# Where ScalarE copies the recurrence's turned state in the first layer of a recurrent stack

## The chip, the cores and the metric

One core of one Trainium2 chip. The metric is the device time of one execution of the whole program, in microseconds (us), as the median of three runs.

## The reference, cut to what matters

The reference is a stack of four layers on x of shape (64, 32, 256). The change touches only the first one, which is a recurrent cell over 32 time steps followed by a feed-forward net whose activations are rounded to 8 bits:

```python
def cell(h, x):                                # one time step, h is 64 x 256
    gi = x @ W_ih + b_ih
    gh = h @ W_hh + b_hh
    i_r, i_z, i_n = jnp.split(gi, 3, axis=-1)
    h_r, h_z, h_n = jnp.split(gh, 3, axis=-1)
    r = jax.nn.sigmoid(i_r + h_r)
    z = jax.nn.sigmoid(i_z + h_z)
    n = jnp.tanh(i_n + r * h_n)
    return (1.0 - z) * n + z * h

def bitlinear(x, w):
    return jnp.einsum('btc,oc->bto', _quant_act(x), _quant_weight(w))
h = bitlinear(x, w_gate_up)                    # 256 -> 2 x 1024
a, b = jnp.split(h, 2, axis=-1)
out = bitlinear(jax.nn.silu(a) * b, w_down)    # 1024 -> 256
x = x + out
```

Each time step needs the state of the one before, so the 32 cells are a chain. The feed-forward net of a step needs only that step's state.

## The kernel before, in words

`phase_layer0` (L442) runs the recurrence and the feed-forward net of the first layer together, in rounds. A round g takes two time steps, the even one (step 2g) and the odd one (step 2g + 1), and with them parts of the net for blocks of 128 tokens (two steps of 64 sequences) that are one to five rounds old. There are 16 rounds with recurrence (g = 0 to 15) and 5 more that drain the net. `works(t)` (L437) is true where t is a block from 0 to 15, so the copy of a block that is four rounds old first stands in round 4.

The order on each engine is written out by hand, in `pe_round` (L491), `act_round` (L546) and `dve_round` (L590). Each engine goes through its list in order and waits on semaphores. For a time step this is the chain:

- TensorE: `pe_step` (L396), eight matmuls of the state with W_hh, which complete the gates in PSUM. The part that needs only x was put there ahead of time by `pe_fill` (L375, L378).
- ScalarE: `gru.act`: sigmoid of both gates (L405), 1 - z (L407), and tanh (L409).
- VectorE: `gru.dve`: five products and sums (L414, L416, L417, L420, L423). L414 waits for the sigmoid, L416 releases the tanh, L420 waits for the tanh, L423 writes the new state as rows.
- TensorE: `pe_turn` (L384) transposes the new state into the bank TURN.
- ScalarE: `act_turned` (L401) copies it from PSUM to SBUF. Its semaphore h_ready releases the next `pe_step`.

The rest of a round is the net. TensorE: transposes of the state (L500) and of its rounded values (L525), the gate and up products (L487, once in each half of the round), the transposes of the block's result (L510) and of the block's rounded inner values (L516), and the down product (L535). ScalarE: the sigmoid of the gate (L543, twice), the copy of the result's transposes (L556, 128x256) and of the inner values' transposes (L560, 128x1024), the copy L566, and the first half of the rounding of the inner values (L573, 128x1024). VectorE: L582 and L587 (twice a round), the maximum L619 and what follows from it (L621 to L632), the second half of the rounding (L596, at the start of the next round, which waits for L573), and the state's own rounding (L602 to L611).

In the kernel before, ScalarE has this order in a full round: the copy L401 of the last round's odd step; then L405, L407, L409 of the even step, L543, L556, L560; then L401 of the even step; then L405, L407, L409 of the odd step, L566, L543, L573. On TensorE, L510 and L516 stand between the even step's turn L384 and the odd step's L396, and L535 stands between the odd step's turn and the next even L396.

No DMA of this layer depends on the change: SyncE loads the next layer's weights at the start of the stage, and GpSimd does nothing in it.

Of the kernel before, what the change touches and what calls it, by code (L numbers as in the profile page):

```python
# [64 lines left out]
def wait(eng, sem, value):  # L65

    if not isinstance(value, int) or value > 0:
        eng.wait_ge(sem, value)  # L68
# [368 lines left out]
def works(tile):  # L437

    return not isinstance(tile, int) or 0 <= tile < NSUB


def phase_layer0(nc, m, w, x1T):  # L442
# [7 lines left out]
    gru = gru_parts(nc, m, 0, c, m.x0T)  # L450
# [87 lines left out]
    def act_gate(g, p, j):  # L538
        act = nc.scalar
        act.wait_ge(s.h_deq, g - 1)  # L540
        act.wait_ge(s.gate_done, (g - 2) * 2 + j + 1)
        wait(act, s.hid_done, (g - 2) * 2 + j - 1)
        nc.scalar.activation(gate[:, j * TILE:(j + 1) * TILE], G[:, :], ACT.Sigmoid,  # L543
                             scale=amax[p][:, 4:5]).then_inc(s.gate_sig, 1)

    def act_round(g, p):  # L546
        act = nc.scalar
        if works(g - 1):
            gru.act_turned(act, g * 2 - 1)
        if works(g):  # L550
            gru.act(act, g * 2)
        if works(g - 2):
            act_gate(g, p, 0)
        if works(g - 5):
            act.wait_ge(s.x1_transposed, g - 4)
            nc.scalar.activation(x1T[:, :, bass.ds((g - 5) * P, P)], X1[:, 0:D].rearrange("p (k t) -> p k t", k=KD),  # L556
                                 ACT.Copy).then_inc(s.x1T_copied, 1)
        if works(g - 4):
            act.wait_ge(s.hid_transposed, g - 3)
            nc.scalar.activation(hidT[p].rearrange("p a b -> p (a b)"), HID16[:, 0:F0], ACT.Copy).then_inc(s.hidT_copied, 1)  # L560
        if works(g):
            gru.act_turned(act, g * 2)
            gru.act(act, g * 2 + 1)
        if works(g - 1):
            act.wait_ge(s.hq_transposed, g)
            nc.scalar.activation(qT[(p + 1) % 2].rearrange("p a b -> p (a b)"), HS16[:, 0:D], ACT.Copy).then_inc(s.hqT_copied, 1)  # L566
        if works(g - 2):
            act_gate(g, p, 1)
        if works(g - 3):

            act.wait_ge(s.hid_recip, g - 2)
            wait(act, s.hid_quant, g - 3)
            nc.scalar.activation(hidr, hid[(p + 1) % 2], ACT.Identity, bias=m.round,  # L573
                                 scale=amax2[(p + 1) % 2][:, 2:3]).then_inc(s.hid_rounded, 1)
# [59 lines left out]
    with nc.Block() as block:  # L634
        @block.tensor
        def _(pe):
            pe.wait_ge(m.ld_gru0, 48)
            pe.wait_ge(m.gate_bias_ready, 2)
            gru.pe_fill(pe, 0)
            rounds(pe, pe_round, 5)  # L640

        @block.scalar
        def _(act):
            rounds(act, act_round, 5)

        @block.vector
        def _(dve):
            dve.wait_ge(m.ld_ct, 32)
            rounds(dve, dve_round, 5)

        @block.sync
        def _(sp):
            w_ih = w.L1_cond_W_ih.rearrange("(k p) n -> p k n", p=P)
            sp.dma_start(m.wih[1][:, :, 0:D], w_ih[:, :, 2 * D:]).then_inc(m.ld_gru1, 16)
            sp.dma_start(m.wih[1][:, :, D:], w_ih[:, :, 0:2 * D]).then_inc(m.ld_gru1, 16)
            sp.dma_start(m.whh[1], w.L1_cond_W_hh.rearrange("(k p) n -> p k n", p=P)).then_inc(m.ld_gru1, 16)
# [1951 lines left out]
```

## Time and profile before

| what | value |
|---|---|
| median of three runs | 2194.19 us (2193.82 to 2200.81) |
| the profiled execution's own time | 2199.55 us |
| its span in the trace | 2197.7 us |
| TensorE, share of the span | 84% |
| VectorE, share of the span | 55% |
| ScalarE, share of the span | 34% |
| mean granted clock of TensorE | 0.902 of full speed |

The profiled execution took 1.85 us more than its span, and 5.36 us more than the median. The recurrence of the first layer lies between about 72 us and 268 us of the span; the second layer, with its own recurrence and its own list of ScalarE's work, starts at about 383 us.

### The profile page before, as it was taken

What the parts mean: (1) busy time and instruction counts of PE and PEld (TensorE: products, weight loads), DVE (VectorE), ACT (ScalarE), POOL (GpSimd) and SP (SyncE); (2) the same over time, 40 slices, a digit from 0 to 9 for tenths busy, and PEclk for the clock granted to TensorE, in tenths of its full rate; (3) what the DMA queues carried; (4) which work ended last, traced back from release to release, by engine and by line L of the source; (5) the groups of instructions that cost most, each with busy time, mean ns of one, the idle gap of its engine ahead of it and who ended that gap; (6) DMA issues with size and microseconds to landing.
All of it is one profiled execution on the core that took longest, in us unless ns stands there. A gap on an engine that the chain in (4) does not pass through costs nothing. (4 is left out here: it accounts for less than half of the span.)

```text
span 2197.7 us, 29279 instructions
## 1 busy us (share of the span) xinstructions
PE 1843.4 (84%) x9904; PEld 1282.7 (58%) x9920; DVE 1213.8 (55%) x2717; ACT 747.1 (34%) x1761; POOL 66.0 (3%) x81
## 2 busy tenths in 40 slices
PE   1788789999668988989599999999979935999992
PEld 1333334456437877877286766666634334999991
DVE  6677744456566666766776666666634221333332
ACT  1255511444312434444253444334422211322220
POOL 0000000000000000000000000000000032000005
PEclk7899955999867999999799999999989956999996
DMA  5000000000414211211400000000061031111103
GB/s 149 29 1 1 1 0 16 8 1 1 141 32 156 58 47 37 61 38 29 131 1 1 1 1 0 0 0 1 1 219 49 1 118 53 33 33 33 36 29 120
DMA packets 65378, 91.66 MB, mean 42 GB/s; under 512 B 4866, under 2 KB 44424, under 8 KB 65015
## 3 DMA queue, kind: packets, MB, share of 16 engines
q1 hardware_dynamic: 61682, 81.83, 12.4%
q0 software_dynamic: 3072, 8.39, 1.2%
q8 instruction: 53, 0.87, 0.2%
q10 hardware_dynamic: 532, 0.25, 0.1%
q14 instruction: 39, 0.31, 0.0%
HBM read 73.44 MB, written 17.02 MB: 41 GB/s over the span
## 5 line engine op out<-in xcount | busy, mean ns | idle before, releaser
L1125 PE MATMUL bank<-tail_parts 128*128 128x512 f32 x2592 | 622.4, 398 | 49.0 <-DVE tail_parts L1532 17.3
L1125 PEld LDWEIGHTS bank<-tail_parts 128*128 128x128 f32 x2592 | 487.0, 191 | 164.3 <-issue 46.9
L1116 ACT ACTIVATE tail_parts<-arena 128x512 fp32r<-128x512 f32 (+1 forms) x241 | 125.4, 554 | 177.5 <-DVE arena L1547 138.8
L2394 ACT ACTIVATE arena<-bank,arena 128x128 f32<-128x128 f32 x312 | 89.3, 369 | 210.7 <-PE bank L2368 108.0
L2368 PE MATMUL bank<-arena,tail_experts 128*128 128x128 f32 x1248 | 146.8, 276 | 0.0
L2368 PEld LDWEIGHTS bank<-arena,tail_experts 128*128 128x128 f32 x1248 | 143.7, 193 | 0.1
L1749 PE MATMUL bank<-arena 128*128 128x512 f32 x256 | 126.9, 622 | 8.6 <-DVE arena L1894 8.6
L1823 ACT ACTIVATE arena<-bank 32x128 f32<-32x128 f32 x256 | 68.8, 269 | 163.8 <-PE bank L1775 159.0
L396 PE MATMUL bank<-arena 128*64 128x384 f32 x512 | 98.0, 503 | 29.4 <-ACT arena L401 29.4
L1809 ACT ACTIVATE arena<-bank,arena 128x512 f32<-128x512 f32 x128 | 87.9, 689 | 59.0 <-PE bank L1125 54.1
L2418 DVE COPY tail_experts<-arena 128x2048 f32 x39 | 47.9, 1227 | 108.6 <-PE bank L2368 108.6
L378 PE MATMUL bank<-arena 128*64 128x384 f32 x512 | 99.5, 509 | 0.0
L1116 DVE CAST tail_parts<-arena 128x256 fp32r<-128x256 f32 (+3 forms) x168 | 56.2, 334 | 58.8 <-PE bank L1125 58.8
L1552 DVE TENSOR_TENSOR tail_parts<-arena,tail_parts 128x512 fp32r<-128x512 f32 x80 | 55.4, 692 | 55.9 <-ACT tail_parts L1116 55.9
L1525 DVE TENSOR_TENSOR tail_parts<-arena,tail_parts 128x512 fp32r<-128x512 f32 x81 | 56.1, 692 | 52.4 <-ACT tail_parts L1116 47.8
L2412 DVE COPY tail_experts<-arena 128x1024 f32 x39 | 27.1, 694 | 104.7 <-PE bank L2357 58.6
L1924 DVE STREAM_TRANSPOSE arena<-arena 32x128 f32<-32x128 f32 x256 | 77.5, 303 | 8.4
L2357 PEld LDWEIGHTS bank<-arena,tail_experts 128*128 128x128 f32 x624 | 78.8, 199 | 5.4 <-issue 2.7
L2357 PE MATMUL bank<-arena,tail_experts 128*128 128x128 f32 x624 | 79.6, 283 | 2.8 <-ACT arena L2394 2.3
L783 PE MATMUL bank<-arena 88*88 88x512 bf16 x180 | 77.0, 631 | 1.5 <-DVE arena L792 1.5
L2378 PE MATMUL bank<-arena 128*128 x312 | 77.8, 392 | 0.0
L1738 PE MATMUL bank<-arena 128*128 128x128 f32 x512 | 68.9, 278 | 9.9 <-DVE arena L1924 9.9
(316 smaller groups left out, 2552.7 us busy)
## 6 DMA issues: line engine op xcount, KB each, us to landing
arena<-router_weights SPq DMA_DIRECT2D x32, 512.0 KB, 4.9
arena<-in_L_ffn_W_dram SPq DMA_DIRECT2D x16, 512.0 KB, 11.2
arena<-in_L_ffn_W_dram SPq DMA_DIRECT2D x8, 1024.0 KB
arena<-in_L_cond_qkv_w_dram SPq DMA_DIRECT2D x1, 6144.0 KB, 23.1
slot_inputs<-arena SPq DMA_DIRECT2D x2, 2496.0 KB, 18.1
arena<-slot_inputs SPq DMA_DIRECT2D x39, 128.0 KB, 2.0
slot_outputs<-arena SPq DMA_DIRECT2D x39, 128.0 KB, 1.7
arena<-in_x_dram SPq DMA_DIRECT2D x2, 1024.0 KB, 11.3
```

The costliest lines, as they stand in the source:

```text
L378: nc.tensor.matmul(A[half(c0), 0:3 * P], xT[:, k, step * B:(step + 1) * B], wih[:, k, c0, :, :], start=False, stop=False)
L396: last = nc.tensor.matmul(A[half(c0), P:4 * P], h[:, k, :], whh[:, k, c0, :, :], start=False, stop=k == KD - 1)
L783: last = nc.tensor.matmul(bank[c % 2 * cuts + q][0:NSB, :], m.ident16[0:NSB, 0:NSB], flat(level[(c * steps + i) % 4])[:, q * TILE:(q + 1) ...
L1116: return nc.scalar.activation(high, x, ACT.Copy) if by_act else nc.vector.tensor_copy(high, x)
L1125: last = nc.tensor.matmul(to, w(a, k), x(b, k), start=start and k == 0 and i == 0, stop=stop and k == chunks - 1 and i == 2)
L1749: last = nc.tensor.matmul(O[k][:, :], m.out_w[g * HG + h][:, k * P:(k + 1) * P], heads_out[g % 2][:, h, :], start=g == 0 and h == 0, stop= ...
L1809: nc.scalar.activation(to[g % 2][:, j, :], QKV[i][:, :], ACT.Identity, bias=m.biasA[:, b:b + 1]).then_inc(s.qk_out, 1)
L1924: v.transpose(probT[i][block_of(b), :, block_of(b)], prob[i][block_of(b), :, :]).then_inc(s.turned_out, 1)
L2357: last = nc.tensor.matmul(UP[:, a * P:(a + 1) * P], w1[:, k, a * P:(a + 1) * P], xT[:, k, :], start=k == 0, stop=k == KD - 1)
L2368: last = nc.tensor.matmul(MID[:, a * P:(a + 1) * P], w2[:, k, a * P:(a + 1) * P], h1T[1 - p][:, k, :], start=k == 0, stop=k == HC - 1)
L2378: last = nc.tensor.matmul(DOWN[:, 0:D], h2T[p][:, k, :], m.e3_w3[:, bass.ds(e, 1), k, :].rearrange("p e n -> p (e n)"), start=False, stop= ...
L2394: nc.scalar.activation(to[:, a, :], of[:, a * P:(a + 1) * P], ACT.Gelu, bias=m.biasB[:, bass.ds(e * HC + (at + a), 1)]).then_inc(out, 1)
```

## The change

Two steps of ScalarE's list are moved. The even step's `act_turned` goes ahead of L556 and L560 instead of behind them. The odd step's `act_turned`, which stood at the start of the next round, goes ahead of L573 of its own round. Nothing is added or removed, and no other engine's list changes.

```diff
     def act_round(g, p):
         act = nc.scalar
-        if works(g - 1):
-            gru.act_turned(act, g * 2 - 1)
         if works(g):
             gru.act(act, g * 2)
         if works(g - 2):
             act_gate(g, p, 0)
+        if works(g):
+            gru.act_turned(act, g * 2)
         if works(g - 5):
             act.wait_ge(s.x1_transposed, g - 4)
             nc.scalar.activation(x1T[:, :, bass.ds((g - 5) * P, P)], X1[:, 0:D].rearrange("p (k t) -> p k t", k=KD),
@@
             nc.scalar.activation(hidT[p].rearrange("p a b -> p (a b)"), HID16[:, 0:F0], ACT.Copy).then_inc(s.hidT_copied, 1)
         if works(g):
-            gru.act_turned(act, g * 2)
             gru.act(act, g * 2 + 1)
         if works(g - 1):
             act.wait_ge(s.hq_transposed, g)
             nc.scalar.activation(qT[(p + 1) % 2].rearrange("p a b -> p (a b)"), HS16[:, 0:D], ACT.Copy).then_inc(s.hqT_copied, 1)
         if works(g - 2):
             act_gate(g, p, 1)
+        if works(g):
+            gru.act_turned(act, g * 2 + 1)
         if works(g - 3):
 
             act.wait_ge(s.hid_recip, g - 2)
```

## Rows read from the trace of the kernel before

**Rows 1.** The page's first line.

```profile
span 2197.7 us, 29279 instructions
```

**Rows 2.** Table of windows, rounds 4 to 14: busy time by engine, granted clock, DMA.

```profile
118.12:261.88 143.76, 118.86 (x737) 53.54 (x748) 107.39 (x288) 75.18 (x154) 0.00 (x0) 1.00 0.00 1
```

**Rows 3.** Waits in 131.19 to 261.88: total us, times, longest us.

```profile
PE bank L396 <- ACT arena L401: 19.9, 20, 1.3
```

**Rows 4.** Timeline of ScalarE, round 5 (odd) and round 6 (even); start us, us.

```profile
135.21 0.69 ACT L543 ACTIVATE arena<-bank,arena 128x512 f32<-128x512 f32 x1
135.80 1.23 ACT L573 ACTIVATE arena<-arena 128x1024 f32<-128x1024 f32 x1
136.93 0.27 ACT L401 ACTIVATE arena<-bank 128x128 f32<-128x128 f32 x1
138.81 0.39 ACT L405 ACTIVATE arena<-bank 128x256 f32<-128x256 f32 x1 [1.61 <-PE bank L396]
...
140.90 0.31 ACT L409 ACTIVATE arena<-arena 128x128 f32<-128x128 f32 x1 [1.27 <-DVE arena L416]
141.42 0.69 ACT L543 ACTIVATE arena<-bank,arena 128x512 f32<-128x512 f32 x1 [0.21 <-PE bank L487]
142.57 0.38 ACT L556 ACTIVATE arena<-bank 128x256 f32<-128x256 f32 x1 [0.46 <-PE bank L510]
143.02 1.02 ACT L560 ACTIVATE arena<-bank 128x1024 bf16<-128x1024 bf16 x1
143.94 0.27 ACT L401 ACTIVATE arena<-bank 128x128 f32<-128x128 f32 x1
```

**Rows 5.** Timeline of TensorE's matmuls over the same stretch.

```profile
131.19 1.51 PE L396 MATMUL bank<-arena 128*64 128x384 f32 x8 [1.28 <-ACT arena L401]
...
135.39 0.27 PE L384 MATMUL bank<-arena 128*128 128x128 f32 x1
135.50 1.04 PE L535 MATMUL bank<-arena 128*128 128x256 bf16 x8
137.25 1.51 PE L396 MATMUL bank<-arena 128*64 128x384 f32 x8 [0.71 <-ACT arena L401]
...
141.99 0.33 PE L384 MATMUL bank<-arena 128*128 128x128 f32 x1 [0.22 <-DVE arena L423]
...
142.37 0.61 PE L516 MATMUL bank<-arena 128*128 128x128 bf16 x8
144.26 1.51 PE L396 MATMUL bank<-arena 128*64 128x384 f32 x8 [1.28 <-ACT arena L401]
```

**Rows 6.** Timeline of VectorE over the same stretch.

```profile
135.93 0.75 DVE L582 SCALAR_TENSOR_TENSOR arena<-bank,arena 128x512 f32<-128x512 f32 x1 [1.08 <-ACT arena L543]
...
139.66 0.68 DVE L596 TENSOR_SCALAR arena<-arena 128x1024 bf16<-128x1024 f32 x1
140.26 0.28 DVE L414 TENSOR_TENSOR arena<-bank,arena 128x128 f32<-128x128 f32 x1
...
141.64 0.29 DVE L423 TENSOR_TENSOR arena<-arena 128x128 f32<-128x128 f32 x1
...
144.19 0.75 DVE L587 SCALAR_TENSOR_TENSOR arena<-bank,arena 128x512 f32<-128x512 f32 x1
```

**Rows 7.** Timeline of TensorE: the odd L396 of round 4 and of round 15.

```profile
118.12 1.51 PE L396 MATMUL bank<-arena 128*64 128x384 f32 x8 [1.28 <-ACT arena L401]
...
261.88 1.51 PE L396 MATMUL bank<-arena 128*64 128x384 f32 x8 [1.28 <-ACT arena L401]
```

**Rows 8.** Timeline, ScalarE and VectorE: what follows a tanh, round 15 and second layer.

```profile
264.72 0.37 ACT L566 ACTIVATE arena<-bank 128x256 bf16<-128x256 bf16 x1
...
265.27 0.29 DVE L420 TENSOR_TENSOR arena<-arena 128x128 f32<-128x128 f32 x1 [0.60 <-ACT arena L409]
...
438.58 0.64 ACT L1002 ACTIVATE arena<-bank 128x256 f32<-128x256 f32 x2
...
438.77 0.29 DVE L420 TENSOR_TENSOR arena<-arena 128x128 f32<-128x128 f32 x1 [0.24 <-ACT arena L409]
```

## The prediction

> **What bounds the kernel now.** I started with the page's first line [rows 1] to have the span, and then went to the stage that the diff touches, since the shares of the whole span say nothing about one list of ScalarE. The table of windows [rows 2] covers the eleven cycles from the odd step of round 4 to the odd step of round 15. The reader is to see that no engine is full there: TensorE is busy for 118.86 of 143.76 us, VectorE for 107.39, ScalarE for 75.18, nothing is transferred, and TensorE has the full clock (1.00, the 2.4 GHz level). So a chain of waits sets the pace. The view of waits [rows 3] names a large one: L396 waited 20 times for the copy L401, 19.9 us in all. There are two such waits per round, and the timelines show that they are different. The odd L396 waits 1.28 us and the even one 0.71 us [rows 5]. The cycle itself comes from the first and last odd L396 [rows 7]: (261.88 - 118.12) / 11 = 13.07 us, and each of the eleven reads alike.
>
> **The chain of one cycle**, counted from T, the start of the odd L396 at 131.19 [rows 5]. L543 of the odd step starts at 135.21 (T + 4.02) [rows 4]. It waits for matmuls that TensorE runs through without a gap from T on. L582 is released by it at 135.93 (T + 4.74) [rows 6]. VectorE then works without idle time through L582, L587, L619 to L632 and L596 up to L414 of the even step at 140.26 (T + 9.07), although that step's sigmoid L405 was there from 138.81 on [rows 4]. L423 follows at T + 10.45 [rows 6], the turn L384 at 141.99 (T + 10.80), and the next odd L396 only at 144.26 (T + 13.07) [rows 5]. That last leg takes 2.27 us, and it alone holds the copies L556 and L560, with L401 behind them [rows 4].
>
> **The even copy, moved ahead of L556 and L560.** The turn L384 ends at 141.99 + 0.33 = 142.32, and ScalarE is free then, since L543 ends at 142.11. The hop from TensorE to ScalarE is 0.05 us: the even L396 ends at 137.25 + 1.51 = 138.76, and L405 starts at 138.81. So L401 starts at 142.37 instead of 143.94, and by the distance from L401 to L396 in today's rows (144.26 - 143.94 = 0.32) L396 could start at 142.69. But TensorE has L510 and L516 to do first; L516 ends at 142.37 + 0.61 = 142.98 by the modelled end. This is what is late next. Measured that way the gain is the idle time of 1.28 us. It may be more, because TensorE starts a matmul before the modelled end of the one before: L535 started at 135.50, 0.16 before L384's end at 135.66 [rows 5]. The ends of this term are therefore 1.28 and 1.44 us; I take the middle, 1.36, so L396 starts at 142.90.
>
> The Trainium skill bears on this term ("TensorE: Matmul & The Clock Gate", step-by-step part of what happens when a matmul is issued): it says that the engine may pull a weight load ahead of matmuls in flight. By that rule the state would be loaded as weights under the last transposes, and the sum would use 1.44 per round, 17.3 us in all. In today's rows the state always comes after TensorE is idle, so no row here shows it.
>
> **What the displaced copies cost.** L556 waits for L510 anyway and starts where it did, at 142.57, with L401 (0.27 long) over by 142.64 and two neighbours of ScalarE overlapping by 0.1 (135.21 + 0.69 = 135.90 against 135.80). L560 waits for L516 and keeps 143.02 to 144.04 [rows 4]. The sigmoid L405 of the odd step comes 1.56 us after L396 (138.81 - 137.25), so at 144.46: 0.42 us of room, and L560 costs nothing. It is awaited by L535, four microseconds later. If L396 came another 0.42 us earlier, L560 would hold L405 up. On VectorE, L414 follows the sigmoid's end (0.39 after its start) by a like hop, so at about 144.90. VectorE is occupied by L587 from 144.19 for 0.75 us [rows 6], less some 0.08 that two neighbours overlap (139.66 + 0.68 = 140.34 against 140.26), which gives 144.86. That just fits; beyond that point VectorE would hold the step, but L384 of the odd step has half a microsecond of room behind TensorE's own work.
>
> **The odd copy, moved ahead of L573.** The odd turn L384 ends at 135.66, so L401 can start where L573 did, at 135.80, instead of 136.93. L396 would be ready at 136.12, but L535 occupies TensorE until 136.54, so the even L396 moves by the 0.71 us of idle time [rows 5]. This gains nothing: the even L414 is not held by its sigmoid but by VectorE's work from L582 on, and that chain starts at L543, which stands ahead of both moved instructions. I cost this edit at 0. Its cover is VectorE's unbroken work up to 140.26, against a sigmoid that would be there from 138.10. Without that cover it would gain up to 0.71 per round. L573 starts about 135.97 and ends at 137.20 instead of 137.03; the only one that waits for it is L596 at 139.66 [rows 6], 2.46 us later, and L405 is due at 138.10. So it costs nothing either.
>
> **Queued behind the new waits.** The moved waits stand in ScalarE's list only. Behind the even one are L556 and L560, whose inputs come later than the turn does; behind the odd one is L573, with the room just worked out. No DMA, and no instruction of SyncE or GpSimd, moves or is passed.
>
> **The sum.** L560 first stands beside a recurrent step in round 4, and round 15 is the last, so 12 rounds have it: 12 x 1.36 = 16.3 us. Rounds 0 to 3 have nothing between L543 and the even copy. The draining rounds have no state copy, and keep their order and length. What follows the layer starts when it ends. Against the profiled execution this is 2199.55 - 16.3 = 2183.2 us. That execution stands 5.4 us above the median, so against the median it is 2194.2 - 16.3 = 2177.9, and I forecast 2178.
>
> **The rivals.**
>
> *A follower delays the semaphore.* Two pairs become neighbours in the even half: L543 is ready before the tanh L409 and follows it directly (its matmuls come 0.71 earlier), and L556 follows L401. In round 15 another copy, L566, stood directly behind the tanh, and L420 then waited 0.60 us instead of 0.24 [rows 8]. Against it: in the second layer L1002 stands as close behind the tanh, and L420 waits 0.24 [rows 8]. Price: 0.36 on the tanh, all on the chain, and on L401 142.69 + 0.36 = 143.05 against 142.90, so 0.15. What is left is 0.85 per round, 10.2 us in 12, so 2184.0.
>
> *Slower: completion is told only when all directly queued followers are done.* L401 would then be seen after L560's end, 144.04 + 0.05 = 144.09, against 144.26 now: 0.17 gained. The tanh would be seen after its follower L543: started at 140.90 + 0.21 = 141.11, ended at 141.80 instead of L409's own 141.21, 0.59 lost. Net 0.42 lost in each of 12 rounds, 5.0 us, so 2199.2. It decides once the delay exceeds 1.36 us per round. The second layer's rows speak against it.
>
> *The odd move counts too*, if VectorE's chain were not what holds L414: 12 x 0.71 = 8.5 us more, so 2169.4. The absence of any idle time before L414 at 140.26 speaks against it.
>
> *Nothing is won.* Were ScalarE's own list, or VectorE's L587, the next thing to hold the odd step, the wait would only change its name: 2194. L587's row allows the whole 1.36, as worked out, and ScalarE is busy for only half of rows 2. That the change doesn't do what it says can hardly be: the list is executed as written.
>
> The Trainium skill has a rule against this change ("TensorE: Matmul & The Clock Gate", the part on the array's architecture, queue depths): ScalarE's queue is strictly first in, first out. A copy waiting for the turn blocks ready work, where L573 used to fill that time. By it alone L573 would be lost time; the rows give the turn as done 0.14 us before ScalarE is free in the odd half, so the queue waits for nothing there.
>
> **How the numbers follow.** Forecast 0.75, follower delay 0.12, odd move too 0.03, nothing won 0.05, slower 0.05. A measurement of this kernel can tell about 0.3%, 6.6 us, from no change. Faster by more holds the first three, 0.90; of the slower case I give 0.03 to beyond 0.3% and 0.02 to within, which makes 0.07 and 0.03. The forecast alone spans 12 x 1.28 = 15.4 to 17.3 us, and the runs of before lie up to 6.6 us above their median: 2176.9 to 2185.4. To hold 8 in 10 the range takes in the follower case with half of that scatter, 2188, and below a few microseconds for TensorE's clock in the stages behind, whose changes fall on other instructions once everything starts earlier: 2172 to 2188.
>
> **What would show it.** Right: a cycle of about 11.7 us between odd L396s; the idle time before the odd L396 near zero, with L401 within 0.4 us of L384's start; no idle time before the odd L414 beyond about 0.1; the even L396 about 5.35 after the odd one instead of 6.06, with L414 still 9.07 after; L384 of the even half waiting over 1 us for L423. Wrong: L420 of the even step idle 0.6; L396 behind L516 by more than its end; or a cycle still near 13.

## The result, and the profile after

The changed kernel takes 2181.66 us in the median of five runs (2178.09 to 2185.51), against 2194.19 us before (also five runs): a ratio of 0.9938, with a 95% interval of 0.9918 to 0.9957. That is 12.5 us less, where 2178 was forecast (2172 to 2188). The profiled execution took 2178.09 us, with a span of 2176.2 us.

The table of windows over the same eleven cycles, from the odd L396 of round 4 to that of round 15 (length, busy time of TensorE, weight loads, VectorE, ScalarE, GpSimd, granted clock, DMA share, GB/s):

```profile
116.62:245.52 128.90, 117.89 (x750) 53.53 (x748) 106.82 (x288) 74.37 (x154) 0.00 (x0) 1.00 0.00 1
```

Against [rows 2] the busy times are the same within 1 us, and the stretch is 14.86 us shorter. One cycle takes 128.90 / 11 = 11.72 us instead of 13.07. Nothing became faster; waiting went away. (Below L572 the changed file's lines are one higher, so L573 is L574, L582 is L583, L587 is L588, and L596 is L597.)

ScalarE's timeline from the odd half of round 5 to the odd half of round 6:

```profile
128.00 0.38 ACT L556 ACTIVATE arena<-bank 128x256 f32<-128x256 f32 x1
128.45 1.02 ACT L560 ACTIVATE arena<-bank 128x1024 bf16<-128x1024 bf16 x1
129.90 0.39 ACT L405 ACTIVATE arena<-bank 128x256 f32<-128x256 f32 x1 [0.43 <-PE bank L396]
...
132.36 0.69 ACT L543 ACTIVATE arena<-bank,arena 128x512 f32<-128x512 f32 x1
132.95 0.27 ACT L401 ACTIVATE arena<-bank 128x128 f32<-128x128 f32 x1
133.10 1.24 ACT L574 ACTIVATE arena<-arena 128x1024 f32<-128x1024 f32 x1
135.18 0.39 ACT L405 ACTIVATE arena<-bank 128x256 f32<-128x256 f32 x1 [0.83 <-PE bank L396]
...
138.05 0.31 ACT L409 ACTIVATE arena<-arena 128x128 f32<-128x128 f32 x1 [2.05 <-DVE arena L416]
138.26 0.67 ACT L543 ACTIVATE arena<-bank,arena 128x512 f32<-128x512 f32 x1
139.50 0.28 ACT L401 ACTIVATE arena<-bank 128x128 f32<-128x128 f32 x1 [0.57 <-PE bank L384]
139.72 0.38 ACT L556 ACTIVATE arena<-bank 128x256 f32<-128x256 f32 x1
```

TensorE's timeline in the same cycle, its matmuls and, for the last L396, its first weight loads (PEld):

```profile
128.34 1.51 PE L396 MATMUL bank<-arena 128*64 128x384 f32 x8
...
132.54 0.27 PE L384 MATMUL bank<-arena 128*128 128x128 f32 x1
132.65 1.04 PE L535 MATMUL bank<-arena 128*128 128x256 bf16 x8
133.62 1.51 PE L396 MATMUL bank<-arena 128*64 128x384 f32 x8
...
139.14 0.33 PE L384 MATMUL bank<-arena 128*128 128x128 f32 x1 [1.00 <-DVE arena L423]
139.30 0.38 PE L510 MATMUL bank<-arena 128*128 128x128 f32 x2
139.52 0.61 PE L516 MATMUL bank<-arena 128*128 128x128 bf16 x8
140.06 0.20 PEld L396 LDWEIGHTS bank<-arena 128*64 128x64 f32 x4
140.06 1.51 PE L396 MATMUL bank<-arena 128*64 128x384 f32 x8
```

And VectorE's:

```profile
129.62 0.75 DVE L588 SCALAR_TENSOR_TENSOR arena<-bank,arena 128x512 f32<-128x512 f32 x1
130.32 0.29 DVE L414 TENSOR_TENSOR arena<-bank,arena 128x128 f32<-128x128 f32 x1
...
133.08 0.75 DVE L583 SCALAR_TENSOR_TENSOR arena<-bank,arena 128x512 f32<-128x512 f32 x1 [1.08 <-ACT arena L543]
...
136.81 0.68 DVE L597 TENSOR_SCALAR arena<-arena 128x1024 bf16<-128x1024 f32 x1
137.41 0.28 DVE L414 TENSOR_TENSOR arena<-bank,arena 128x128 f32<-128x128 f32 x1
...
138.46 0.29 DVE L420 TENSOR_TENSOR arena<-arena 128x128 f32<-128x128 f32 x1 [0.24 <-ACT arena L409]
138.79 0.29 DVE L423 TENSOR_TENSOR arena<-arena 128x128 f32<-128x128 f32 x1
```

The reader is to see three things. The two waits of L396 for L401 [rows 3, 5] are gone: the L396 rows have no bracket, which is where the profile gives the idle time in front of an instruction. A wait of 1.00 us has appeared ahead of the even turn L384, for L423; before it was 0.22 [rows 5]. And the even L414 starts at 137.41, which is T + 9.07 as before [rows 6], although its L396 is 0.78 us earlier. From the even turn to the next odd L396 it is now 140.06 - 139.14 = 0.92 us, where it was 2.27.

### The profile page after: what moved, and what is told of

Same layout as the page of the kernel before. It is cut to its first block and busy times, and to the rows that moved or that the text cites. A ratio compares the mean times of both kernels' runs of the same rounds, so it can differ in the third digit from the quotient of the medians.

```text
span 2176.2 us, 29294 instructions
## 1 busy us (share of the span) xinstructions
PE 1843.5 (85%) x9919; PEld 1284.7 (59%) x9920; DVE 1212.8 (56%) x2717; ACT 746.4 (34%) x1761; POOL 65.9 (3%) x81
## 5 line engine op out<-in xcount | busy, mean ns | idle before, releaser
L396 PE MATMUL bank<-arena 128*64 128x384 f32 x512 | 98.6, 506 | 5.1 <-ACT arena L401 5.1
L784 PE MATMUL bank<-arena 88*88 88x512 bf16 x180 | 77.0, 634 | 1.5 <-DVE arena L793 1.5
```

The lines of the kernel that those rows point to most:

```text
L396: last = nc.tensor.matmul(A[half(c0), P:4 * P], h[:, k, :], whh[:, k, c0, :, :], start=False, stop=k == KD - 1)
L784: last = nc.tensor.matmul(bank[c % 2 * cuts + q][0:NSB, :], m.ident16[0:NSB, 0:NSB], flat(level[(c * steps + i) % 4])[:, q * TILE:(q + 1) ...
```

## The experiments

The code that each edit shows is that of `act_round` unless it says otherwise. Cycles are those between odd L396s in the timelines, in undisturbed rounds, which are those in which the granted clock stays at 1.00.

**The even copy alone.** The odd copy goes back to where it was.

```diff
+        if works(g - 1):
+            gru.act_turned(act, g * 2 - 1)
         if works(g):
             gru.act(act, g * 2)
...
             act_gate(g, p, 1)
-        if works(g):
-            gru.act_turned(act, g * 2 + 1)
```

> The even copy goes ahead of L556 and L560; the odd copy stays where it was, behind the rounding L573. My theory (only the even copy was on the chain): the cycle between odd L396s is 11.72 us as with the whole change, the even L396 is again 6.06 us after the odd one, L414 of the even step stays 9.07 after it with no idle time before it, and the time is that of the whole change, about 16 us below the kernel before. Rival (both copies count): a cycle of 12.4 us, so some 8 us slower than the whole change.

Measured: 2177.99 us (five runs), against 2195.19 for the kernel before on the same chip, ratio 0.9922 (0.9909 to 0.9936). The cycle is 11.72 us, from an odd half of 6.05 and an even half of 5.67:

```profile
128.64 1.51 PE L396 MATMUL bank<-arena 128*64 128x384 f32 x8
...
134.69 1.51 PE L396 MATMUL bank<-arena 128*64 128x384 f32 x8 [0.71 <-ACT arena L401]
...
139.43 0.33 PE L384 MATMUL bank<-arena 128*128 128x128 f32 x1 [0.23 <-DVE arena L423]
...
140.36 1.51 PE L396 MATMUL bank<-arena 128*64 128x384 f32 x8
```

The even half of the change is all of it but 0.2 us. Counted from the odd L396 of round 0, that of round 15 comes after 168.8 us here (77.07 to 245.84) and after 168.6 us in the changed kernel (76.93 to 245.52), and the difference is there by round 4. In the full rounds the odd half only moves some 0.77 us (1.00 - 0.23) per round of TensorE's waiting from in front of the even L396 to in front of the even L384.

**The odd copy alone.** The mirror image: L401 of the odd step ahead of the rounding, the even one behind L560.

```diff
             act_gate(g, p, 0)
-        if works(g):
-            gru.act_turned(act, g * 2)
...
         if works(g):
+            gru.act_turned(act, g * 2)
             gru.act(act, g * 2 + 1)
```

> The odd copy goes ahead of the rounding L573; the even copy stays behind L556 and L560. My theory: TensorE's wait before the even L396 goes away (0.71 us a round) and nothing else moves: cycle 13.07 us, time as before within 0.3%, at most 0.3 us less in the layer, from the first rounds. Rival (both count): a cycle of about 12.4 us and some 8 us less.

Measured: 2202.03 us (five runs), ratio 1.0038 (1.0024 to 1.0052), so slower than before on the same chip (2195.19 us), which neither theory had. Seven of the eleven cycles are 13.07 us, as my theory has it; the other four are 14.5 to 14.6. The timeline and two windows around the first such place show why (length, busy times, granted clock as above):

```profile
126.51 0.81 PE L487 MATMUL bank<-arena 128*128 128x512 bf16 x3
128.32 0.33 PE L384 MATMUL bank<-arena 128*128 128x128 f32 x1 [1.00 <-DVE arena L423]
128.49 0.38 PE L510 MATMUL bank<-arena 128*128 128x128 f32 x2
128.70 0.61 PE L516 MATMUL bank<-arena 128*128 128x128 bf16 x8
...
130.60 2.83 PE L396 MATMUL bank<-arena 128*64 128x384 f32 x8 [1.28 <-ACT arena L401]
```

```profile
122.80:130.01 7.21, 5.46 (x35) 2.44 (x35) 6.62 (x20) 3.45 (x7) 0.00 (x0) 1.00 0.00 0
130.60:133.35 2.75, 2.75 (x8) 0.76 (x8) 0.69 (x1) 0.00 (x0) 0.00 (x0) 0.50 0.00 0
```

The granted clock was 1.00 (2.4 GHz) up to 130.0, where TensorE had just waited 1.00 us, worked for about 1 us on the turn and the transposes, and begun another wait of 1.28. Then it was 0.50 (1.2 GHz), and the eight matmuls L396, which are on the chain, took 2.83 us instead of 1.51. Each of the four long cycles begins with such an L396 of 2.83 us, and so does the odd step of round 15, behind the last of the eleven. In the other seven of the twelve rounds the same two waits left the clock at 1.00; what picks the rounds is open. In the kernel before, nearly the same sum of waiting (2.21 us against 2.28) is spread: 0.71 in one half of the round, 0.22 and 1.28 in the other [rows 5], and the clock stays at 1.00 [rows 2].

**The odd copy alone, with the wait filled.** In `pe_round`, on top of the last kernel, six matmuls that nobody uses go in front of the even turn.

```diff
         if works(g):
+            if works(g - 2):
+                for a in range(6):
+                    nc.tensor.matmul(bank[1][:, P:3 * P], m.ident16, m.wdT[:, a, :], start=a == 0, stop=a == 5)
             gru.pe_turn(pe, g * 2)
```

> As odd_only, with six extra matmuls (128x256, bf16) in a part of PSUM that nobody reads, where TensorE waits 1.00 us for L423 in front of the even L384. My theory: odd_only is slower than the kernel before only because TensorE's waits now lie together around the even turn (1.00 and 1.28 us), and the granted clock falls to half in some rounds; the extra matmuls fill 0.65 us of the wait, the clock stays at 1.00 through rounds 4 to 15, every cycle is 13.07 us and the time is that of the kernel before. Rival (something in the odd copy's new place costs time by itself): as slow as odd_only, 6 to 8 us above the kernel before.

The window over rounds 4 to 14, and the place of the wait (L508 are the six added matmuls):

```profile
118.00:262.48 144.48, 125.30 (x804) 60.00 (x815) 108.17 (x289) 74.49 (x156) 0.00 (x0) 1.00 0.00 1
```

```profile
141.35 0.82 PE L508 MATMUL bank<-arena 128*128 128x256 bf16 x6
142.53 0.33 PE L384 MATMUL bank<-arena 128*128 128x128 f32 x1 [0.35 <-DVE arena L423]
```

The clock is 1.00 throughout and every cycle is 13.07 or 13.08 us. The layer ends 5.8 us earlier than with the odd copy alone (299.5 against 305.3) and 0.9 us later than before (298.6). Of that remainder 0.8 us arises in rounds 2 and 3, where the added matmuls stand too: from the odd L396 of round 0 to that of round 3 it is 29.47 us instead of 28.71. So more work on TensorE made the layer shorter, and no loss beyond the clock's is left in rounds 4 to 15. In the whole time it shows only in part: 2200.51 us (twelve runs), against 2196.15 for the kernel before on the same chip, ratio 1.0014 (1.0000 to 1.0027). The median, 4.4 us above, lies between my theory and the rival; the layer's own length decides between them. What is left of the 4.4 us lies behind the layer, where this kernel has no edit, and its cause is open.

**How much room the odd copy has.** On top of the even copy alone, the rounding ahead of the odd copy is done twice, or three times, to the same values.

```diff
             wait(act, s.hid_quant, g - 3)
+            if works(g):
+                extra = sem("extra_0")
+                for q in range(1):        # 2 in the second kernel
+                    nc.scalar.activation(hidr, hid[(p + 1) % 2], ACT.Identity, bias=m.round,
+                                         scale=amax2[(p + 1) % 2][:, 2:3]).then_inc(extra, 1)
+                    act.wait_ge(extra, (g - 3) * 1 + q + 1)
```

> As even_only, with the rounding of the inner values done twice ahead of the odd copy in the rounds with recurrence (extra work, same values, each waiting for the one before: about 1.26 us). My theory: the odd copy has 1.03 us of room before VectorE's work stops covering it (L414 at T + 9.07 against a sigmoid ready for it at T + 8.04), so the first 1.26 us cost only 0.23 us a round: cycle 11.95 us. Rival (no cover, the odd copy is on the chain): cycle 12.98 us. A wrong cover on the generous side: cycle still 11.72.

> As late_1 with the rounding done three times ahead of the odd copy, 2.52 us late. My theory: 2.52 - 1.03 = 1.49 us a round over even_only: cycle 13.21 us, and 1.26 more than late_1, with idle time before the even L414 that ends with the sigmoid L405. Rival (no cover): cycle 14.24 us. If the chain ran elsewhere altogether, no growth from late_1 to late_2.

Measured once each: 2209.99 and 2213.25 us. In both the clock falls in many rounds (only three of the first kernel's eleven cycles are undisturbed), so the totals don't answer the question; the undisturbed cycles do: 12.54 and 13.82 us. The growth between them, 1.28, is one rounding with its wait, as expected, and in the second kernel the even L414 waits 1.42 us for the sigmoid. But the first 1.26 us cost 0.82 (12.54 - 11.72) and not 0.23. The timeline of the first kernel shows what was missing in my account:

```profile
158.84 0.29 DVE L414 TENSOR_TENSOR arena<-bank,arena 128x128 f32<-128x128 f32 x1 [0.15 <-ACT arena L405]
...
160.08 0.44 PE L500 MATMUL bank<-arena 128*128 128x128 f32 x2
160.23 0.29 DVE L423 TENSOR_TENSOR arena<-arena 128x128 f32<-128x128 f32 x1
...
160.57 0.81 PE L487 MATMUL bank<-arena 128*128 128x512 bf16 x3
...
161.22 0.27 PE L384 MATMUL bank<-arena 128*128 128x128 f32 x1
```

L414 is at T + 9.30 (T = 149.54), exactly where I put it. But L384 starts 0.99 us after the start of L423, where 0.35 us is enough when nothing else holds it (139.14 - 138.79 in the changed kernel). So the turn could have come 0.64 us earlier. It has no idle time before it: it stands in TensorE's list behind L500 and L487, which follow the late L396. So the odd copy has a second receiver, TensorE's own queue. L384 comes 4.36 us after the even L396 here (161.22 - 156.86), so this queue becomes the bound when the even L396 is more than 10.80 - 4.36 = 6.44 after T. That is only 0.38 us later than in the kernel before (6.06), and VectorE's cover of 1.03 ends later. (In the changed kernel, with the even L396 at T + 5.28, the room is 1.16 us.)

**Less of VectorE's work ahead of L414.** In `dve_round`, the maximum is taken over 64 of 1024 values; the rest of that reduction is left out.

```diff
-            nc.vector.tensor_reduce(b[:, 0:1], hid[p], AX.X,
+            nc.vector.tensor_reduce(b[:, 0:1], hid[p][:, 0:64], AX.X,
```

> The changed kernel, with the maximum of the inner values (L619 of before) taken over 64 of 1024 values, so it leaves out most of that reduction: about 1.05 us less of VectorE's work ahead of the even L414. My theory: cycle 11.72 - 1.05 = 10.67 us, because L384 at T + 9.75 still comes behind TensorE's own list (T + 9.64). Rival (the chain is ScalarE's or TensorE's): cycle near 11.72.

Measured once, 2163.34 us. The reduction takes 0.22 us instead of 1.22, and the cycle is 10.72 us, 1.00 shorter: the whole saving arrives. VectorE's unbroken work from L583 to the even L414 is on the chain.

**A version that uses this.** On top of the changed kernel, nothing is left out, but both halves of the inner values' rounding move into idle time: ScalarE's half between L407 and L409 of the even step, VectorE's half behind the odd L423.

```diff
     def act(eng, step, between=None):            # in gru_parts
...
         nc.scalar.activation(zc, z, ACT.Identity, bias=m.ones[:, 0:1], scale=-1.0).then_inc(s.z_rest, 1)
+        if between:
+            between()
...
-        if works(g - 3):                         # end of act_round
...
         if works(g):
-            gru.act(act, g * 2)
+            gru.act(act, g * 2, round_hidden)    # the moved rounding
+        else:
+            round_hidden()
...
             gru.dve(dve, g * 2 + 1)              # in dve_round
+        if works(g - 3):
+            dve.wait_ge(s.hid_rounded, g - 2)
+            wait(dve, s.hid_transposed, g - 3)
+            nc.vector.tensor_scalar(hidq, hidr, ROUND, 127.0, ALU.subtract, ALU.min).then_inc(s.hid_quant, 1)
```

> The changed kernel, with the rounding of the inner values taken off the chain: its ScalarE half (L573 of before) goes between L407 and L409 of the even step, where ScalarE idles for 2.05 us, and its VectorE half (L596 of before) goes behind the odd step's L423, where VectorE idles for 1.08 us. My theory (VectorE's work from L582 to the even L414 is on the chain): the even L414 comes 0.60 earlier, cycle 11.72 - 0.60 = 11.12 us, 12 x 0.60 = 7.2 us less than the changed kernel. Rival (TensorE's own list stands right behind as the next bound: the even L384 can't come before the even L396 + 4.36 = T + 9.64): it leaves all of 0.60, since T + 10.20 is still later. Rival (the two moved instructions collide with L409 or L582): less than 0.3 a round.

> The changed kernel once more, beside the others on the same chip. The layer's gain is fixed by its chain: cycle 11.72 us, 16.3 us less up to the odd L396 of round 15; the whole time again 12 to 18 us below the kernel before, with the rest decided by TensorE's clock in later stages.

On the same chip the kernel before took 2196.15 us, the changed kernel 2182.4 us (six runs; ratio 0.9938, 0.992 to 0.9957) and this one 2175.45 us (six runs; ratio 0.9908, 0.9886 to 0.993): 6.95 us less than the changed kernel, against 7.2 expected. The cycle is 5.28 + 5.84 = 11.12 us, as expected. VectorE's rows, odd half and the start of the even step:

```profile
131.06 0.69 DVE L622 TENSOR_SCALAR arena<-arena 128x1024 bf16<-128x1024 f32 x1
132.23 0.75 DVE L589 SCALAR_TENSOR_TENSOR arena<-bank,arena 128x512 f32<-128x512 f32 x1 [0.48 <-ACT arena L545]
...
135.83 0.21 DVE L639 TENSOR_SCALAR arena<-arena 128x1 f32<-128x1 f32 x1
135.96 0.28 DVE L416 TENSOR_TENSOR arena<-bank,arena 128x128 f32<-128x128 f32 x1
```

The moved L622 takes the idle time ahead of L589 (0.48 left of 1.08), and L416, the even step's first product, follows directly behind L639, at T + 8.47. (This file's lines are two higher in the cell.) The near agreement of the medians is in part luck: the runs of each kernel spread over 9 to 12 us, and in the traces the odd L396 of round 15, counted from that of round 0, comes only 6.2 us earlier (162.4 against 168.6). Of the twelve times 0.60 us, 0.5 is lost in each of rounds 3 and 4, where the moved rounding holds up the tanh (the product that needs the tanh waits 0.74 us instead of 0.24). So the rival of a collision was right in those two rounds, and in the full ones the tanh starts just as the rounding ends, with no room left. This is the fastest kernel of the study among those that leave nothing out.

## Why the prediction was right

**The chain and its cycle.** Forecast 11.71 us from T + 9.07, T + 10.80 and a last leg of 0.91; measured 11.72, with L384 at T + 10.80 and a leg of 0.92. The even copy alone gives the same cycle. L516 is what is late next, as said: L396 starts 0.54 us after it, 0.07 before its modelled end, near the middle of the two ends taken (1.28 and 1.44); 13.07 - 11.72 = 1.35 per round. The two ends came from rows, but the middle was only a choice between them, and that it hits within 0.01 is luck. By the rule of the Trainium skill on weight loads ("TensorE: Matmul & The Clock Gate", step-by-step part) it would have been 1.44, 0.09 too much: the first weight loads of L396 start at 140.06, together with its matmuls, so no row here shows the state loaded under the transposes before. Over the layer the odd L396 of round 15 comes at 245.52 instead of 261.88 [rows 7], 16.4 us earlier, against a sum of 16.3.

**The odd copy costed at nothing.** Right, and for the changed kernel by the mechanism given: the even L396 is 5.28 after the odd one (5.35 forecast), and L414 stays at T + 9.07. The odd copy at 132.95 has no idle time before it, so the rounding behind it was not kept waiting for the turn. But its cover was described too generously. I named VectorE's work alone; TensorE's list ahead of the even turn ends the cover 0.65 us sooner (0.38 against 1.03), as the doubled rounding showed. And I gave the odd half no effect on the clock. By itself it costs: the same sum of waiting, put together around one turn, let the clock fall. In the whole change this does not arise: the even half takes the 1.28 away at the same time, and the clock is 1.00 with the wait of 1.00 alone. One reading was loose: 138.81 and 138.10 are starts of the sigmoid, and L414 can follow only some 0.4 us later; the cover of 1.03 counts that.

**The displaced copies.** L560 is over 0.43 us before L405 and costs nothing; 0.42 of room was forecast. VectorE just fits as well, as forecast: L588, at work from 129.62 for 0.75 us, is followed with no idle time by the odd L414 at 130.32, 1.98 us after its L396 (2.00 forecast).

**The rivals.** No follower delays a semaphore in the full rounds: L420 waits 0.24 with L543 right behind the tanh (138.05, 138.26), and L396 starts as early as TensorE allows with L556 right behind L401. The slower rival falls with it. The odd move does not count, as the two halves apart show, and that nothing is won is excluded by the cycle.

**From the layer to the median.** The term that came out smaller is the whole time: 12.5 us between the medians, and 13.8 when repeated, against 16.3. The interval, 9.4 to 18.0 us, holds the forecast. The profiled executions show where the rest can hide. From the first matmul behind the layer (L783, L784 or its like) to the end of the span, in code that no edit touches:

| kernel | layer's end at, us | from there to the end, us |
|---|---|---|
| before | 298.6 | 1899.1 |
| changed | 282.6 | 1893.6 |
| changed, again | 283.1 | 1897.4 |
| even copy alone | 282.3 | 1898.6 |
| odd copy alone | 305.3 | 1894.9 |
| odd copy alone, filled | 299.5 | 1903.0 |
| idle rounding | 276.1 | 1895.6 |
| short maximum | 267.2 | 1894.3 |
| rounding twice | 309.0 | 1899.1 |
| rounding three times | 319.0 | 1892.4 |

The layer's end repeats within 0.5 us (the changed kernel twice), and the rest scatters by 10.6 us, in no order that follows the edits. The two profiled spans of before and after differ by 21.5 us, which is 16.0 from the layer and 5.5 from this scatter. TensorE's clock in the later stages fits as the cause: its mean over the last column's stretch is 0.91 in the five executions that took 1892.4 to 1895.6 us, and 0.90 in the five that took 1897.4 to 1903.0. No experiment tests it.

## What to carry to other kernels

When a copy is all that the next step waits for, look from the turn to the next step for what was put between them on the copying engine; that leg of the chain gives its whole length back, up to the next engine's own queue. A wait in a profile has several covers, and the smallest counts: ask both what computes meanwhile and what stands in the receiving engine's queue. Moving a wait on TensorE for no gain is not always free: two waits that came to lie together lowered its clock for the matmuls behind them in five of twelve rounds here. Where a small gain is spread over a scatter in later stages, judge it by the stage's own length in the trace.

## What was not expected of the hardware

The granted clock reacted to how the waiting was laid out and not only to its sum. With the odd copy alone it fell to 0.50 in five of twelve rounds. In all twelve, two waits of 1.00 and 1.28 us had only the turn and the transposes, about 1 us of work, between them; with 2.21 us of waiting spread over the round, as before, it never fell in rounds 4 to 14. Filling 0.65 us of the first wait with useless matmuls kept it at 1.00 and made the layer 5.8 us shorter.

In round 15 of the changed kernel L420 again waited 0.60 us for the tanh, as in [rows 8], while in all full rounds it waited 0.24, with L543 as close behind the tanh. It is 0.59 or 0.60 there in all ten traces. What sets the one round apart is that the copy of the bf16 transposes and then L543 both follow at once; the cause was not tested.
